# Skip terms in their own buffer, a transform slice's output in the layer's input buffer, and the ternary sums spread over slots

### Which function is being tuned?

```python
x = x + 0.5 * ffn(layernorm(x))       # hidden = silu(x W1') * (x W3'); fwht(hidden) W2'
x = x + attention(layernorm(x))
x = x + 0.5 * ffn(layernorm(x))
x = x + 0.5 * ternary(layernorm(x))   # ((silu(x G' * gs) * (x U' * us)) D') * ds
x = x + state(layernorm(x))           # n = layernorm(x): tanh(n B') C' + D * n
x = x + 0.5 * ternary(layernorm(x))
```

### Which lines change?

It has five parts. (1) GpSimd's product of tile and skip row goes to a buffer of its own (`sg[:, 2, :]`) for the state-space tiles, and each is done as soon as its tile is normalised; ScalarE's normalisation of chunk 0 waits for the turns, and the first silu into that buffer after the stage waits for all skip terms. (2) ScalarE's output of the second transform slice goes to blocks 3 and 4 of `xs` and not to `stage`. (3) In the ternary passes the four sums stand one ahead of the seed in slots 8, 9 and 10 and one behind the adds of slot 9. (4) Three orders change: ScalarE's `w13_split(1)` goes ahead of `seed_w` in the first unit, `att_split(2)` ahead of the first turns, and VectorE's `state_low(2, 1)` behind four normalisations. (5) At the end GpSimd finishes tiles 0, 2, 4, 6 and not 0, 2, 4, 5.

```diff
-SUMS = {4: {8: (0, 1), 9: (2, 3)}, 5: {}, 6: {8: (0, 1), 9: (2, 3)}, 7: {}}
-FINISHED_BY_POOL = (0, 2, 4, 5)
+FIRST_SUMS, LAST_SUMS = {8: 0, 9: 1, 10: 2}, {9: 3}
+FINISHED_BY_POOL = (0, 2, 4, 6)
...
         def stage_of(s, j):
+            if s == 1:
+                return xs[:, 4 - j // 2, j % 2, :]
             return stage[j][:, :] if s < 3 else x[:, 3 * TT + j, :]
...
                 act.wait_ge(fw_full, 4 * s + j + 1)
-                if 0 < s < 3:
-                    act.wait_ge(scratch_done[j], 16 * s)
+                if s == 2:
+                    act.wait_ge(scratch_done[j], 32)
...
             def silu_c12(ps, s):
...
+                if u == passes[BEFORE_S].u0:
+                    act.wait_ge(skip_done, 2 * PT)
...
+                if u == 0:
+                    w13_split(1)
                 seed_w(u)
                 if last and following:
                     convert(following, 2)
-                if u == 0:
-                    w13_split(1)
...
                         act.wait_ge(skip_done, PT + i + 1)
+                        act.wait_ge(sturn_ready, i + 1)
                         normalise(CH * 5, i, next_tile(0, i)).then_inc(xn_ready, 1)
...
             fw_split(6)
+            att_split(2)
             for tile in range(TT):
                 turn_out(tile, tile, BV + tile)
-            att_split(2)
...
-            def skip(tile, out):
+            def skip(tile, out, term):
 
-                step(pool.tensor_tensor(tile, tile, skip_row[:, :], ALU.mult))
-                pool.tensor_tensor(out, out, tile, ALU.add).then_inc(skip_done, 1)
+                step(pool.tensor_tensor(term, tile, skip_row[:, :], ALU.mult))
+                pool.tensor_tensor(out, out, term, ALU.add).then_inc(skip_done, 1)
+
+            def state_skip(c, i):
+                n = TT * (c - 2) + i
+                pool.wait_ge(sn_ready, n + 1)
+                pool.wait_ge(skip_done, PT + n)
+                skip(s_tile(c, i), x[:, TT * c + i, :], sg[:, 2, :])
...
             chunk()
+            pool.wait_ge(c22_read, S_UNIT)
+            state_skip(2, 0)
+            state_skip(2, 1)
             chunk()
-            for i in range(TT):
-                pool.wait_ge(sturn_ready, i + 1)
-                skip(s_tile(2, i), x[:, PT + i, :])
+            state_skip(2, 2)
+            state_skip(2, 3)
+            state_skip(3, 0)
+            state_skip(3, 1)
             chunk()
-            for i in range(TT):
-                pool.wait_ge(sturn_ready, TT + i + 1)
-                skip(s_tile(3, i), x[:, PT + TT + i, :])
-                if i == 0:
-                    chunk()
+            state_skip(3, 2)
+            chunk()
+            state_skip(3, 3)
...
             def ternary_slot(ps, s):
...
+                if follower(ps) and s in FIRST_SUMS:
+                    sums(follower(ps), FIRST_SUMS[s])
                 seed_z(u)
...
+                if follower(ps) and s in LAST_SUMS:
+                    sums(follower(ps), LAST_SUMS[s])
                 sum_c22(u)
...
                 state_low(2, 0)
-                state_low(2, 1)
                 dve.wait_ge(xn_ready, plan.s_turn + TT)
                 for i in range(TT):
                     normalise(CH * 5 + 1, i, next_tile(1, i))
+                state_low(2, 1)
```

More of the change, by code:

```diff
@@ L1734, in _ @@
                 pool.wait_ge(turn_ready, n + 1)
-                skip(xn[:, tile % TT, :], x[:, tile, :])
+                skip(xn[:, tile % TT, :], x[:, tile, :], xn[:, tile % TT, :])
             chunk()
+            pool.wait_ge(c22_read, S_UNIT)
+            state_skip(2, 0)
+            state_skip(2, 1)
             chunk()
-            for i in range(TT):
-                pool.wait_ge(sturn_ready, i + 1)
-                skip(s_tile(2, i), x[:, PT + i, :])
+            state_skip(2, 2)
+            state_skip(2, 3)
+            state_skip(3, 0)
+            state_skip(3, 1)
             chunk()
-            for i in range(TT):
-                pool.wait_ge(sturn_ready, TT + i + 1)
-                skip(s_tile(3, i), x[:, PT + TT + i, :])
-                if i == 0:
-                    chunk()
+            state_skip(3, 2)
+            chunk()
+            state_skip(3, 3)
             chunk()
@@ L2055, in extra @@
             def extra(ps, s, n):
-                late, final, tiles, steps = (table[ps.no].get(s, ()) for table in (LATE, FINISH, STATS, SUMS))
+                late, final, tiles = (table[ps.no].get(s, ()) for table in (LATE, FINISH, STATS))
                 if n < len(late):
@@ L2074, in extra @@
                     norm_stat(tiles[n] % TT)
[L2075 to L2078, removed]
             def convert_next(ps, m):
```

### What does the profiler show before the change?

The page is one execution under the profiler, slowest core; times in us unless marked ns, Lnnn a source line. Parts: engine busy times, 40 slices in busy tenths (PEclk is TensorE's granted clock), DMA queues, the critical chain, the costliest instruction groups (busy, mean ns, idle before and its releaser), DMA issues. The chain is left out here.

```text
span 1734.0 us, 21354 instructions
## 1 busy us (share of the span) xinstructions
PE 1708.5 (99%) x7696; PEld 1391.4 (80%) x7696; DVE 1158.8 (67%) x1802; ACT 826.4 (48%) x1350; POOL 125.9 (7%) x188
## 2 busy tenths in 40 slices
PE   8999999999999999999999999999999999999998
PEld 6788888888888888888888888887777778687786
DVE  8977668677775655754446544457668769867866
ACT  5744544455575543434324243224546465555534
POOL 1000000000012220000000000000000234100001
PEclk9999999999999999999999999999999999999999
DMA  9775555699985000344445344443756651365665
GB/s 331 263 278 219 213 192 188 256 358 362 371 332 201 1 1 1 109 164 164 155 152 186 112 162 164 164 156 122 265 216 226 224 218 67 143 227 212 238 218 219
DMA packets 76236, 340.33 MB, mean 196 GB/s; under 512 B 7905, under 2 KB 18529, under 8 KB 70497
## 3 DMA queue, kind: packets, MB, share of 16 engines
q1 hardware_dynamic: 76128, 338.93, 52.2%
HBM read 259.73 MB, written 79.17 MB: 195 GB/s over the span
## 5 line engine op out<-in xcount | busy, mean ns | idle before, releaser
L511 PE MATMUL psum<-xc_hi,w 128*128 128x512 f32 x1544 | 611.0, 396 | 5.5 <-DVE xc_lo L1856 1.8
L513 PE MATMUL psum<-xc_lo,w 128*128 128x512 f32 x1544 | 602.3, 390 | 0.0
L511 PEld LDWEIGHTS psum<-xc_hi,w 128*128 128x128 f32 x1544 | 289.8, 188 | 90.1 <-ACT psum L1257 11.1
L515 PE MATMUL psum<-xc_hi,w 128*128 128x512 f32 x928 | 361.3, 389 | 0.0
L511 PE MATMUL psum<-w,hid 128*128 128x512 f32 x864 | 338.8, 392 | 3.8 <-DVE x L2157 1.8
L515 PE MATMUL psum<-w,hid 128*128 128x512 f32 x864 | 336.6, 390 | 0.0
L513 PEld LDWEIGHTS psum<-xc_lo,w 128*128 128x128 f32 x1544 | 290.2, 188 | 56.6
L1889 DVE TENSOR_TENSOR x<-psum,x 128x512 f32<-128x512 f32 x256 | 173.2, 687 | 148.0 <-PE psum L515 147.8
L513 PE MATMUL psum<-w,hid 128*128 128x512 f32 x544 | 211.8, 389 | 0.0
L1913 DVE TENSOR_TENSOR hid<-sg,hid 128x512 fp32r<-128x512 f32 x216 | 148.9, 700 | 91.5 <-ACT hid L1276 87.2
L515 PEld LDWEIGHTS psum<-xc_hi,w 128*128 128x128 f32 x928 | 174.2, 188 | 36.5
(11 more groups left out here) (161 smaller groups left out, 2017.0 us busy)
## 6 DMA issues: line engine op xcount, KB each, us to landing
w<-w_kept SPq DMA_DIRECT2D x186, 896.0 KB, 6.5
w<-w_kept SPq DMA_DIRECT2D x94, 512.0 KB, 7.5
w_kept<-w SPq DMA_DIRECT2D x16, 1792.0 KB, 7.5
w_kept<-prep SPq DMA_DIRECT2D x12, 1792.0 KB, 7.9
w_kept<-w SPq DMA_DIRECT2D x16, 512.0 KB, 6.4
w_kept<-prep SPq DMA_DIRECT2D x12, 512.0 KB, 9.0
att_raw<-in_att_w SPq DMA_DIRECT2D x4, 1024.0 KB, 8.9
x<-in_x SPq DMA_DIRECT2D x4, 1024.0 KB, 12.0
```

Of the source, the lines that this page charges most:

```text
L511: pe.matmul(out, a_hi, b_hi, start=start, stop=False, skip_group_check=onto)
L513: last = pe.matmul(out, a_hi, b_lo, start=False, stop=stop and zero == "a", skip_group_check=onto)
L515: last = pe.matmul(out, a_lo, b_hi, start=False, stop=stop, skip_group_check=onto)
```

### How long did it take before?

| | before |
|---|---|
| median of 3 runs | 1736.27 us (1734.2 to 1736.42) |
| profiled execution | 1735.74 us, span 1734.0 us |
| TensorE busy | 1708.5 us, 99% of the span |
| VectorE, ScalarE, GpSimd busy | 1158.8, 826.4, 125.9 us |
| granted TensorE clock | 0.999 |
| TensorE idle from 0 to 20 us | 7.1 us, most of it ahead of the transform's first input |
| TensorE idle from 60 to 80 us (first pass starts) | 3.4 us |
| TensorE idle from 1450 to 1500 us (state-space stage) | 5.0 us |
| TensorE idle from 1700 us to the end | 5.6 us |
| ScalarE's wait at 22.9 us for the store of the first transform slice | 6.0 us |
| GpSimd's skip terms of chunks 2 and 3 | 1454.7 to 1482.0 us, 1.3 to 1.7 us for each of 16 operations |

### Did it help?

About level: a run takes 0.36% less time than it did.

| | before | after |
|---|---|---|
| median | 1734.88 us (7 runs, 1734.2 to 1736.75) | 1728.94 us (7 runs, 1728.47 to 1730.3) |
| ratio, 95% interval | | 0.9964 (0.9953 to 0.9976) |
| span of the profiled execution | 1734.0 us | 1727.1 us |
| TensorE busy | 1708.5 us | 1705.9 us |
| VectorE, ScalarE, GpSimd busy | 1158.8, 826.4, 125.9 us | 1156.4, 825.3, 128.3 us |

A forecast was written before the change was run, and what follows sets the result against it. TensorE was taken to bound the kernel, busy 1708.5 of 1734.0 us. Terms 1.6 + 0.6 + 2.0 + 0.6 + 0.4 + 0.4 = 5.6 us, taken as 4.8 for overlapping waits: 1731.5 us, range 1728.5 to 1735.5.

The forecast's parts named there:

- Ternary sums: Ternary layers: one sum a slot instead of two among the adds takes perhaps 0.4 of about 1.5 us of small idles.
- way to the other side: Earlier GpSimd work slows VectorE's statistics and low halves; sums ahead of seeds delay TensorE in six slots: 1740 us.
- Split of the second weight block ahead of a copy that waits: Start of the first pass: the split moves into ScalarE's idle time and TensorE's single wait goes, 1.6 us back.
- Second transform slice without its wait for a store: First pass: the slice no longer waits 6.0 us for stores; 0.6 of 1.8 us behind low conversions comes back.
- Normalisations free of GpSimd's skip terms: State-space stage: VectorE's four normalisations no longer slowed beside skip terms; about 2.0 of 2.1 us of turn idles go.
- a pause of 1.06 us before a psum bank came free: State-space stage: some 0.6 of the 1.06 us that TensorE waited for a psum bank was to go.
- Tail: Kernel's end: VectorE's last two adds took 1.49 us; one moves to GpSimd, 0.4 us.

### Why was the prediction right in the total and where it missed?

Main cause of the outcome: the four sums of a ternary pass, taken out from among VectorE's adds and put one ahead of a slot's seed. With these sums alone put back among the adds, the changed kernel took 1732.48 instead of 1728.94 us: 3.5 us of 5.9 us in all. That the forecast of 4.8 us faster came near the measured 5.9 us is luck: misses of both signs, one of them of 3 us, nearly cancelled.

1. Ternary sums, forecast 0.4 us. This is the term that was mis-sized: it is 3.5 us. The place was seen (two sums a slot among VectorE's adds), but the price was taken as a small part of about 1.5 us of idle time. The pauses of these slots alone are 1.9 us in the trace of before (four for `y`, 1.0 us, and two for a ScalarE copy, 0.9 us), and they went altogether, not by a quarter. The adds take partial sums out of psum banks, so a sum ahead of an add holds up the matmuls that need its bank. TensorE's three pauses per pass, 0.25, 0.24 and 0.44 us in the second, all went, and each had cost about 0.3 us more than its row said. A matmul's row lasts 0.39 us while matmuls follow each other every 0.23 us; a pause is counted only from the end of the last row, so 0.16 us of it is hidden, and the first matmul behind it shows 0.50 us and puts its follower at 0.34 us instead of 0.23. So 0.93 us of recorded pauses are 0.93 + 3 x 0.27 = 1.7 us of lost time, and the traces laid side by side gave 1.7 to 1.8 us at the three stalls of either pass. A smaller stall that stays took 0.2 us of it back each time, so the traces give 3.2 us for the two passes, where the medians give 3.5. The way to the other side that the forecast named, sums ahead of the seeds that delay TensorE in six slots, did not come: with one sum a slot the seed started 0.3 us later, in time VectorE had waited before. With two sums ahead of the seed the kernel took 1735.77 against 1735.76 us: no gain was measured.

2. Split of the second weight block ahead of a copy that waits, forecast 1.6 us: right in mechanism. TensorE gained 1.8 us there. With that part alone the kernel took 1734.86 against 1735.76 us (0.9 us, with an interval that holds 0), and its trace kept the gain. In the whole change 0.7 us went again 13 us later, where ScalarE waited 2.16 us instead of 0.64 for a DMA of transformed weights; these land at about the same time in every trace, and so became the next limit.

3. Second transform slice without its wait for a store, forecast 0.6 us: wrong by the trace, where that part alone is 0.3 us slower by 90 us; its measured time, 1735.72 against 1734.92 us with an interval of about 1.5 us either way, shows no gain. ScalarE did the four copies 5 us sooner and then waited 5.95 us for GpSimd's shift and scale of the next tiles, which came no sooner. The order that came with it put a 1.9 us attention split ahead of ScalarE's copy of the turned tiles. TensorE paused 0.75 us for the banks that they held, and its next sixteen matmuls took 4.59 us instead of 3.80. Most of the 1.7 us came back by 68 us, because TensorE had waited there for a low conversion that came no later now. The slice's output and this order were not tried apart.

4. Normalisations free of GpSimd's skip terms, forecast 2.0 us: right in mechanism and size. Four took 3.76 us instead of 5.77 (GpSimd's last skip term still ran beside the first two), the three turns behind them paused 0.18 us in all instead of 2.08, and TensorE gained 2.3 us. The further 0.6 us forecast from a pause of 1.06 us before a psum bank came free, 10 us later, was wrong; it stayed at 1.06 us, since the add that frees the bank stands in VectorE's queue behind a low conversion whose high half ScalarE makes only when TensorE's own earlier matmuls are done, so the pause moved along with TensorE.

5. That skip terms done earlier could slow VectorE was named as the way to the other side and priced at nothing in the sum; it cost 1.0 us. Two low halves near 1457 us took 3.51 us instead of 2.50 beside GpSimd, and TensorE's pause behind the add that follows them rose from 0.27 to 1.28 us. VectorE's statistics, named beside the low halves, were not slowed: four took 2.46 us, as before. With only the skip terms' buffer and time and the order of one low half changed, 1.0 us lost and 2.3 us gained are both there, and the kernel took 1734.40 against 1735.76 us.

6. Tail, forecast 0.4 us: not seen. VectorE had one add less at the end, but that add took 1.03 us instead of about 0.7 beside GpSimd, whose last three adds took 5.27 us instead of 4.71. From the last matmul's start to the end the traces show 5.9 us before and 6.1 after. This was not tried alone.

By the medians the parts do not add up one by one: alone the sums, the skip terms, the split and the slice gave 2.5, 1.4, 0.9 and -0.8 us, 4.0 together, and 5.9 in one kernel. By the ratios that stand beside the medians they gave 2.6, 1.7, 1.2 and -0.2 us, 5.4 together, against 6.2. The intervals, about 1.6 us either way for each part, cover either gap. Something else may stand behind it, too. With the sums alone, TensorE gained 3.1 us in the ternary passes, but the granted clock fell from 2.4 to 1.2 GHz right after the paused turns of the state-space stage, and 1.6 us were lost. The same fall stands in the trace with the transform slice alone. It stands in none of the three traces in which the skip terms are moved and the turns no longer pause, and of the five traces with pausing turns it stands in two. The mean granted clock that is listed for each execution points the same way. It is 0.998, the lowest usual value, in 12 of 54 executions of the kernel before, which took 1736.4 to 1738.1 us, and in 8 of 44 of the four kernels that keep the pausing turns, but in none of the 22 of the two other kernels with moved skip terms, nor in the 7 of the changed kernel, one of which is listed at 0.951 with an ordinary time. So part of the gain of the skip terms may be clock that is no longer lost. Where in an execution the clock was lost is not listed, and the two traced falls stand in executions listed at 0.999, so the share of this in the medians stays open.

### What carries over to other kernels?

A short stall of a pipelined engine costs more than its row shows: add the overlap of the rows and the slow restart to each, which here nearly doubled six stalls of 0.2 to 0.4 us. Elementwise work for the next stage fits where the engine waits anyway, and only as much of it as fits there: one sum of 1.22 us ahead of the seed was nearly free, two in one slot gave back everything. When a part of a change is priced, the work that it moves has to be priced against the engine that runs beside its new place as well as its old one.

### What did the runs show of the hardware?

GpSimd and VectorE slow each other only in some pairs of operations. Beside GpSimd's products and adds of 128x512 f32, two of VectorE's low halves with both inputs in SBUF took 3.51 us in the changed kernel; two others took 1.29 us in the kernel before, at 1448.67 us, while GpSimd stood idle. Four adds with one input in psum took 2.45 us beside GpSimd, from 1463.1 to 1465.6 us, as much as the same four in the kernel before (at 1465.94 us) with hardly any of GpSimd's work beside them:

```profile
1463.13 2.45 DVE L2171 TENSOR_TENSOR x<-psum,x 128x512 f32<-128x512 f32 x4
```

```profile
1462.29 1.30 POOL L1720 TENSOR_TENSOR sg<-y,skip_row 128x512 f32<-128x512 f32 x1
1463.66 1.30 POOL L1721 TENSOR_TENSOR x<-x,sg 128x512 f32<-128x512 f32 x1
```

The Trainium skill, "SBUF — State Buffer", section "SBUF: two separate sides", says that the two engines share one pair of ports under an exclusive lock, and that a VectorE operation with two SBUF inputs takes it against a GpSimd operation that reads SBUF. By that rule the low halves are held up and the adds from psum are not, and these traces agree. The GpSimd operation can be the one that is held up: the first skip product of the changed kernel took 3.56 us instead of 1.30, and meanwhile VectorE ran four adds and two low halves with both inputs in SBUF at their usual speed. GpSimd's product, and VectorE's rows beside it:

```profile
1443.70 3.56 POOL L1720 TENSOR_TENSOR sg<-xn,skip_row 128x512 f32<-128x512 f32 x1 [1.54 <-issue]
```

```profile
1442.41 2.48 DVE L1919 TENSOR_TENSOR x<-x,y 128x512 f32<-128x512 f32 x4
1444.82 1.28 DVE L1927 TENSOR_TENSOR hid<-sg,hid 128x512 fp32r<-128x512 f32 x2
```

TensorE's granted clock fell to its lower level, 1.2 GHz, without a long pause: in the kernel with the sums alone it followed pauses of 0.50, 0.78 and 0.78 us among turns of 0.6 us, and it cost 1.6 us. In the kernel before, pauses of 0.51, 0.79 and 0.78 us at the same place left it at 2.4 GHz in the traced execution, so these pauses alone do not settle it. The Trainium skill, "TensorE: Matmul & The Clock Gate", section "A second HAM failure mode: psum-queue depth-cycling", tells of a kernel of N=512 matmuls that cycles through psum banks, whose small idles between groups of matmuls are frequent enough that the clock goes up and down between its two levels. Two of these traces agree in that short pauses stand ahead of the fall, here among turns of 128 columns.
